# Starting the first layer of a four-layer graph-attention stack behind fewer adjacency masks, and writing its layers out

## The chip, the cores and the metric

The kernel runs on one core of one Trainium2 chip. The metric is the device time of one execution in microseconds (us). The kernel before takes 757.74 us (median of 3 runs, 757.70 to 758.35).

## What is computed

Four graph-attention layers follow each other on the same 4096 nodes with 64 features and the same 4096 x 4096 adjacency matrix `adj` of int32. Each layer computes

```
Wh = x @ W                                  # the third layer has no W
e  = leaky_relu((Wh @ a1)[:, None] + (Wh @ a2)[None, :])
p  = softmax(where(adj > 0, e, -big), axis=1)
x  = layernorm(x + elu(p @ Wh))             # the third layer has no elu
```

## The kernel before

The scores depend on a node i only through s_i = Wh a1 and on a neighbour j only through d_j = Wh a2, and leaky_relu has two slopes. So the softmax sum splits into two masked sums: over neighbours with s_i + d_j positive, and over the others. For each, the weights exp(d_j) or exp(slope d_j) are multiplied into Wh once (`values`), and TensorE sums them under a 0/1 mask in fp8.

A layer has 4 quarters of 1024 rows i (`g`), and a quarter has 16 turns (`c`) of two blocks of 128 neighbours j. In one turn:

- ScalarE makes the comparison s_i + d_j > 0 for the two blocks (`steps`, L1045, 128x1024 each); in the layers after the first VectorE makes one of eight such blocks (L1328);
- VectorE combines it with the adjacency mask into the "positive" edges (L1355) and the "negative" edges (L1360), one instruction each;
- TensorE multiplies them, 16 matmuls for each part (L954).

In the first layer VectorE also makes the masks: each of 128 tiles of 512 KB of int32 (4 quarters x 32 blocks) is loaded by SP's queue (L833) into one of 10 staging places and turned into fp8 by `make_mask` (L1203), which frees its place for the tenth load behind. The masks stay in SBUF for the other layers. `masks_before(turn)` says how many are made when a turn begins: 2 per turn and an advance that is `AHEAD_FIRST` = 22 at the first turn and falls to 8 at turn 60.

Each engine has its own program, and their order is written by hand. In the first quarter of the first layer the values are still being made: VectorE multiplies a group of four blocks (`values`, L1278), ScalarE rounds it to fp16 (`split`, L1083), VectorE makes the rest (`low_part`, L1263); the products of each two turns wait for one group. A constant shift, the maximum of d over all nodes, keeps the exponentials in range: `find_dmax` (L1243) on VectorE, a transpose on TensorE (`spread_dmax`, L870), `find_shift` (L1251), `subtract_shift` (L1256, L1257), and `make_v` on ScalarE (L1068 to L1072). `squares` (L1021) on ScalarE and the W squares (L1056, L891, L1250) only check the range of the values; `row_factors` (L1295 to L1314) reads both.

In the quarters after, the epilogue of the quarter before is spread over the turns: ScalarE empties the positive sums (`evacuate`, L1100, in turn 1), VectorE adds the negative ones (L605), divides, adds, normalises (L615 to L671, with one step on GpSimd, L665), and the next layer's projections are made (L856, L1113, L863, L1017).

The first and the last layer are written out. The two between them are one hardware loop (`Fori`, L785) on TensorE, ScalarE, VectorE and GpSimd, whose semaphore waits compare with register values, each followed by a no-op (`apart`). SP's queue has no such loop.

Of the kernel before, what the change touches and what calls it, by code (L numbers as in the profile page):

```python
# [8 lines left out]
AX_X = mybir.AxisListType.X  # L9
# [8 lines left out]
P = 128  # L18
N = 4096
D = 64  # L20
L = 4
NB = N // P
G = 8
# [8 lines left out]
S_COL, D_COL, H_COL = 0, 1, 2  # L32
# [3 lines left out]
WG = 4  # L36
# [5 lines left out]
NC = NB // CT  # L42
# [2 lines left out]
SRING = 3  # L45
LENT = 7
LENT_FIRST = 4
EARLY_MASKS = (6, 12)
AHEAD_FIRST, AHEAD_LAST, MASKED_AT = 22, 8, WG * NC - 4
VT = 4  # L50
NV = NB // VT
EARLY = 24
# [97 lines left out]
def apart(eng, turn):  # L150

    if not isinstance(turn, int):
        eng.nop(nofuse=True)
# [521 lines left out]
def fast(nc, m, x_in, adjT, ws, wTs, avecs, out):  # L675
    with ExitStack() as ctx:
        def sem(name):
            return ctx.enter_context(nc.semaphore("f_" + name))
# [27 lines left out]

        dmax_ready = sem("dmax_ready")
        dmax_in_psum = sem("dmax_in_psum")
        shift_ready = sem("shift_ready")
        dm_ready = sem("dm_ready")  # L710
        exp_ready = sem("exp_ready")
# [67 lines left out]

            return 2 * l + part  # L780

        def layers(eng, layer):

            layer(0, True, False)
            with eng.Fori(1, L - 1) as l:  # L785
                layer(l, False, False)
            layer(L - 1, False, True)

        def act_tiles(c, first):

# [50 lines left out]
        def _(pe):  # L841
# [38 lines left out]
            for b in range(WB):  # L880
                last = spread(m.proj[:, b, S_COL:S_COL + 1], b // GB, b % GB)
            last.then_inc(i_srow_in_psum, 1)
            pe.wait_ge(i_srow_ready, 1)
            pe.wait_ge(i_proj_ready, G)

            def spread_dmax(l):
                pe.wait_ge(dmax_ready, l + 1)
                apart(pe, l)
                if isinstance(l, int) and l == 0:
                    pe.wait_ge(wsquare_ready, 1)  # L890
                    nc.tensor.matmul(m.ps[:, SETUP_BANK, P:P + (L - 1) * D], m.one[0:D, :].to_broadcast([D, P]),  # L891
                                     w_squares.rearrange("p l n -> p (l n)"), start=True, stop=True, skip_group_check=True)
                spread(dmax, SETUP_BANK, 0).then_inc(dmax_in_psum, 1)

            def spread_next(l, g, half, last_layer):

# [76 lines left out]
            def layer(l, first, last_layer):  # L973
                if first:
                    spread_dmax(l)
                for g in range(WG):
                    for c in range(NC):
                        if g == 0 and c * CT % VT == 0:
                            pe.wait_ge(low_ready, l * NV + c * CT // VT + 1)
                            apart(pe, l)  # L980
                        for part in range(2):
                            products(l, g, c, first, part)
                        if setup(g, first, last_layer):
                            w, at_transpose, _, at_project, _ = setup(g, first, last_layer)
                            source = l - 1 if g == 0 else l
                            if c == at_project:
                                project_setup(source * WG + w, w, source, (l * WG + g) * 2 + 2)
                            if c == at_transpose:
                                transpose_setup(source * WG + w, w, source)
                        if c in SPREAD_AT and not (g == WG - 1 and last_layer):  # L990
                            spread_next(l, g, SPREAD_AT.index(c), last_layer)
                        if g == 0 and c == HSUM_AT:
                            if first:
                                pe.wait_ge(shift_ready, 1)
                            else:
                                pe.wait_ge(proj_ready, l * WG)
                                apart(pe, l)
                            for n in range(G):
                                hs = nc.tensor.matmul(m.ps[:, SETUP_BANK, 0:GB * F], m.ones,  # L999
                                                      m.proj[:, n * GB:(n + 1) * GB, H_COL:],  # L1000
                                                      start=n == 0, stop=n == G - 1)
                            hs.then_inc(hsum_in_psum, 1)
                        if c == TINY_AT[g]:
                            empty_rows(l)
                        if g == WG - 1 and not last_layer and c == DMAX_AT:
                            pe.wait_ge(proj_ready, l * WG + WG - 1)
                            apart(pe, l)
                            spread_dmax(l + 1)

            layers(pe, layer)  # L1010
            pe.wait_ge(bad_ready, 1)
            nc.tensor.matmul(m.ps[:, SETUP_BANK, 0:1], m.ones, bad, start=True, stop=True).then_inc(bad_in_psum, 1)

# [1 line left out]
        def _(act):  # L1015
# [38 lines left out]
                copy_proj(n, n).then_inc(i_proj_ready, 1)  # L1054
            act.wait_ge(wa_ready, 1)
            nc.scalar.activation(w_squares, m.wall[0:D, 1:L, H_COL:], ACT.Square, scale=D ** 0.5).then_inc(wsquare_ready, 1)  # L1056
            for n in range(G):
                act.wait_ge(i_proj_ready, n + 1)
                if n >= 1:
                    act.wait_ge(square_ready, n)  # L1060
                squares(n).then_inc(square_ready, 1)

            def make_v(l, part, first):

# [69 lines left out]
            def layer(l, first, last_layer):  # L1134
                for g in range(WG):
                    early = g == WG - 1 and not last_layer
                    soon = g == 0 or early
                    for c in range(NC):
                        steps(l, g, c, first, last_layer)
                        if g == 0 and first:  # L1140
                            if c == 0:
                                make_v(l, 0, True)
                                split(l, 0, True)
                            if c % 2 == 0 and c // 2 + 1 < NV:
                                split(l, c // 2 + 1, True)
                        if c in SROW_AT and not (g == WG - 1 and last_layer):
# [27 lines left out]
                        if g == 0 and c == NC - 1:  # L1174
                            row_exponentials(l)

            layers(act, layer)
            evacuate(L * WG - 1)
            exponential(nc, act, m, epi, L * WG - 1)
            centered_squares(nc, act, m, epi, L * WG - 1)  # L1180
# [2 lines left out]
        def _(dve):  # L1183
# [49 lines left out]
                nc.vector.tensor_copy(xT_all[:, n * GB // 2 * P:(n + 1) * GB // 2 * P], m.ps[:, n, 0:GB // 2 * P]).then_inc(i_xT_ready[1], 1)  # L1233
            for n in range(EARLY_MASKS[0]):
                make_mask(n)
            dve.wait_ge(i_srow_in_psum, 1)
            nc.vector.tensor_scalar(m.srow[:, 0, :], m.ps[:, 0:2, :].rearrange("p a n -> p (a n)"), K, None, ALU.mult
                                    ).then_inc(i_srow_ready, 1)
            for n in range(EARLY_MASKS[0], EARLY_MASKS[1]):
                make_mask(n)  # L1240

            def find_dmax(blocks):
                nc.vector.tensor_reduce(dmax, m.proj[:, 0:blocks, D_COL], op=ALU.max, axis=AX_X  # L1243
                                        ).then_inc(dmax_ready, 1)

            def find_shift(l):
                dve.wait_ge(dmax_in_psum, l + 1)
                apart(dve, l)
                if isinstance(l, int) and l == 0:
                    nc.vector.tensor_reduce(wsquare, m.ps[:, SETUP_BANK, P:P + (L - 1) * D], op=ALU.max, axis=AX_X)  # L1250
                nc.vector.tensor_reduce(shift, m.ps[:, SETUP_BANK, 0:P], op=ALU.max, axis=AX_X).then_inc(shift_ready, 1)  # L1251
                dve.wait_ge(shift_ready, l + 1)
                apart(dve, l)
# [36 lines left out]
            def row_factors(l):  # L1290
# [10 lines left out]
                if isinstance(l, int) and l == 0:  # L1301


                    nc.vector.tensor_reduce(edge_cases[:, 2:3], m.stats[:, 0:G + 1], op=ALU.max, axis=AX_X)
                nc.vector.tensor_reduce(edge_cases[:, 1:2], dm, op=ALU.min, axis=AX_X).then_inc(row_step, 1)
                dve.wait_ge(row_step, l * ROW + 3)
# [55 lines left out]

            def layer(l, first, last_layer):
                if first:
                    dve.wait_ge(i_proj_ready, G)
                    find_dmax(NB)
                    dve.wait_ge(i_srow_ready, 1)
                    find_shift(l)
                    subtract_shift(slice(0, NB))
                    dve.wait_ge(dm_ready, 1)  # L1370
                    steps(0, 0, 0, True, False)
                    for n in range(EARLY_MASKS[1], AHEAD_FIRST):
                        make_mask(n)
                    values(l, 0, True)
                    values(l, 1, True)
                    low_part(l, 0, True)
                for g in range(WG):
                    early = g == WG - 1 and not last_layer
# [85 lines left out]
                            if c == (NORM_SOON if soon else NORM_AT):  # L1464
                                normalize(nc, dve, m, epi, k, x)

            layers(dve, layer)
            k, x = L * WG - 1, m.x[:, NB - WB:, :]
            combine_sums(nc, dve, m, epi, k, WG - 1, us)
            quotient(nc, dve, m, epi, k, x)  # L1470
# [9 lines left out]
        @block.gpsimd  # L1480
        def _(pool):
            nc.gpsimd.memset(m.ident[:], 0.0).then_inc(zeroed, 1)
            pool.wait_ge(zeroed, 1)
            nc.gpsimd.affine_select(out=m.ident[:], in_=m.ident[:], compare_op=ALU.not_equal, fill=1.0, base=0,
                                    pattern=[[-1, P]], channel_multiplier=1).then_inc(ident_ready, 1)
            pool.wait_ge(const_ready, 1)

            def layer(l, first, last_layer):
                for g in range(WG):
                    if g == 0 and first:  # L1490
                        continue
                    inverse_deviation(nc, pool, m, epi, l * WG + g - 1)

            layers(pool, layer)
            inverse_deviation(nc, pool, m, epi, L * WG - 1)


# [28 lines left out]
```

## Time and profile before

| | before |
|---|---|
| median of 3 runs | 757.74 us |
| profiled execution / its span | 756.82 us / 755.0 us |
| VectorE busy | 609.2 us (81%) |
| TensorE matmul busy | 590.7 us (78%) |
| ScalarE busy | 584.6 us (77%) |
| mean granted TensorE clock | 0.954 |

"Busy" is the time in which an engine has an instruction under way. No engine is busy throughout, so the profile must be read by stages; the page's 40 slices of 18.9 us show VectorE at 9 tenths nearly throughout slices 5 to 12, the first layer, and all three engines between 6 and 9 tenths after it. DMA moves 408 to 411 GB/s in slices 2 to 4 and next to nothing from slice 13 on.

### The profile page before, as it was taken

How to read it: one execution, taken by the hardware profiler on the slowest of the kernel's cores; microseconds unless marked ns; L12 is line 12 of the kernel's file. 1: busy time of each engine (PE TensorE's matmuls, PEld its weight loads, DVE VectorE, ACT ScalarE, POOL GpSimd, SP SyncE). 2: the span in 40 equal slices, each digit the busy share in tenths (PEclk: the TensorE clock that was granted, in tenths of full speed). 3: DMA queues.
4: the chain of work that ended last, by engine and by line, in shares of the span. 5: the costliest groups of instructions: out<-in, count | busy, mean ns of one | idle time of the engine just before them, and what ended most of it. 6: DMA issues, size and time to landing. Idle time of an engine off the chain costs nothing.

```text
span 755.0 us, 22455 instructions
## 1 busy us (share of the span) xinstructions
PE 590.7 (78%) x8696; PEld 551.6 (73%) x8696; DVE 609.2 (81%) x1187; ACT 584.6 (77%) x697; POOL 39.0 (5%) x22
## 2 busy tenths in 40 slices
PE   3247887879787888979796788979787788989890
PEld 3246777768677777979785788969787678989790
DVE  2689999999989878777777877778679978887973
ACT  1447877897779787888889677888889787989960
POOL 0000001010020100000010100000010100000010
PEclk9659999999999999999999999999999999999995
DMA  5999888988660000000000000000000000000000
GB/s 143 411 408 409 295 289 308 366 288 283 211 226 2 3 1 2 3 2 2 3 2 5 2 3 2 3 2 3 2 2 2 2 1 2 17 2 16 2 16 16
DMA packets 27968, 70.88 MB, mean 94 GB/s; under 512 B 11472, under 2 KB 11472, under 8 KB 27856
## 3 DMA queue, kind: packets, MB, share of 16 engines
q1 hardware_dynamic: 27856, 69.37, 26.0%
q8 instruction: 73, 1.20, 0.6%
q14 instruction: 39, 0.32, 0.1%
HBM read 68.31 MB, written 1.05 MB: 92 GB/s over the span
## 4 chain that ended last, share of the span: by engine, by line
PE 27%; DVE 25%; issue 18%; ACT 17%; DMA 5%; POOL 3%; SPq 2%; DVEq 1%; ACTq 1%; POOLq 0%
PE ps L954 21%; ACT steps L1045 14%; DVE edges L1355 6%; DMA stage<-in_adjT_dram 5%; DVE edges L1360 5%; DVE mask L1203 4%; POOL small L665 3%; DVE sums L605 2%; PE ps L999 2%; DVE vals L1263 1%; PE ps L863 1%; DVE sums L621 1%; PE ps L968 1%; DVE sums L615 1%; ACT sums L1100 1%
## 5 line engine op out<-in xcount | busy, mean ns | idle before, releaser
L954 PE MATMUL ps<-vals,edges 128*128 128x130 f16 x8192 | 519.9, 221 | 119.8 <-DVE edges L1355 97.6
L954 PEld LDWEIGHTS ps<-vals,edges 128*128 128x128 fp8e4 x8192 | 486.8, 97 | 152.6 <-issue 91.3
L1045 ACT ACTIVATE steps<-srow,cols 128x1024 fp8e4<-128x1024 f32 x464 | 495.6, 1139 | 9.7 <-DVE cols L1257 8.3
L1355 DVE SCALAR_TENSOR_TENSOR edges<-steps,mask 128x512 uint32<-128x512 uint32 x256 | 175.9, 687 | 54.0 <-ACT steps L1045 45.5
L1360 DVE TENSOR_TENSOR edges<-steps,mask 128x512 uint32<-128x512 uint32 x256 | 175.4, 685 | 1.3 <-PE ps L954 0.9
L665 POOL TENSOR_TENSOR small<-small,halfneg 128x8 f32<-128x8 f32 x16 | 38.3, 2394 | 706.2 <-DVE small L658 706.2
L1203 DVE TENSOR_SCALAR mask<-mask 128x1024 fp8e4<-128x1024 int32 x82 | 56.2, 688 | 5.4 <-DMA mask<-in_adjT_dram 5.2
L1131 ACT ACTIVATE srow<-ps 128x512 f32<-128x512 f32 x30 | 17.9, 596 | 54.6 <-PE ps L870 54.6
L605 DVE SCALAR_TENSOR_TENSOR sums<-ps,cols,sums 128x130 f32<-128x130 f32 x128 | 34.8, 345 | 15.3 <-ACT sums L1100 15.1
L1328 DVE TENSOR_SCALAR steps<-srow,cols 128x1024 fp8e4<-128x1024 f32 x48 | 35.9, 747 | 0.6 <-DVE cols L1257 0.5
L1203 DVE TENSOR_SCALAR mask<-stage 128x1024 fp8e4<-128x1024 int32 x46 | 31.6, 688 | 4.8 <-DMA stage<-in_adjT_dram 4.8
L1100 ACT COPY sums<-ps 128x390 f32<-128x390 f32 (+1 forms) x48 | 18.1, 447 | 12.4 <-PE ps L954 12.4
L1017 ACT COPY proj<-ps 128x264 f32<-128x264 f32 x32 | 11.0, 380 | 18.6 <-PE ps L863 18.2
L671 DVE SCALAR_TENSOR_TENSOR x<-sums,small 128x512 f32<-128x512 f32 x16 | 11.0, 690 | 15.8 <-POOL small L665 15.8
L1113 ACT COPY shared<-ps 128x512 f32<-128x512 f32 x12 | 7.0, 584 | 19.3 <-PE ps L856 19.3
L870 PE MATMUL ps<-ident,proj 128*128 128x128 f32 x128 | 19.8, 281 | 0.0
L968 PE MATMUL ps<-hsum,tiny 1*128 1x195 f32 (+1 forms) x96 | 18.3, 321 | 0.0
L1278 DVE TENSOR_TENSOR stage<-proj,cols 128x260 f32<-128x260 f32 x48 | 17.6, 424 | 0.6
L1083 ACT ACTIVATE vals<-sums 128x520 f16<-128x520 f32 x8 | 5.1, 637 | 16.6 <-DVE sums L1278 16.5
L1083 ACT ACTIVATE vals<-stage 128x520 f16<-128x520 f32 x24 | 15.0, 625 | 2.5 <-DVE stage L1278 2.5
L1263 DVE SCALAR_TENSOR_TENSOR vals<-vals,stage 128x520 f16<-128x520 f16 x24 | 16.6, 694 | 0.0
L968 PEld LDWEIGHTS ps<-hsum,tiny 1*128 1x128 f32 x96 | 15.2, 183 | 1.8
(78 smaller groups left out, 253.8 us busy)
## 6 DMA issues: line engine op xcount, KB each, us to landing
mask<-in_adjT_dram SPq DMA_DIRECT2D x82, 512.0 KB, 6.7
stage<-in_adjT_dram SPq DMA_DIRECT2D x46, 512.0 KB, 6.3
x<-in_x_dram SPq DMA_DIRECT2D x4, 256.0 KB, 4.2
out_dram<-x SPq DMA_DIRECT2D x8, 128.0 KB, 2.5
wall<-in_W_dram SPq DMA_DIRECT2D x6, 16.0 KB, 2.0
sums<-in_a_dram SPq DMA_DIRECT2D x4, 0.5 KB, 2.0
sums<-in_WT_dram SPq DMA_DIRECT2D x3, 16.0 KB, 2.1
```

What stands on the lines that cost most here:

```text
L605: nc.vector.scalar_tensor_tensor(m.sums[:, b, :], m.ps[:, N_BANK + j, n * 2 * F:(n + 1) * 2 * F], us[:, g * WB + b:g * WB + b + 1], m.sums ...
L665: nc.gpsimd.tensor_tensor(m.deviation, m.square_sum, m.halfneg[:], ALU.pow).then_inc(e.rstd_ready, 1)
L954: last = nc.tensor.matmul(sums, m.edges[:, slot, u, b * P:(b + 1) * P], vals[:, t, part::2, :], start=t == 0 and n == 0, stop=t == NB - 1, ...
L968: nc.tensor.matmul(m.ps[:, P_BANK + j, 0:n * 2 * F].rearrange("p (n f) -> p n f", n=n)[:, :, 0:F], m.tiny[0:1, :].to_broadcast([1, P]), m. ...
L1045: last = nc.scalar.activation(m.steps[:, c % TRING, u, :], m.srow[:, g % 2, :], ACT.Relu, scale=-1.0, bias=d_column(g, last_layer)[:, t:t ...
L1083: nc.scalar.activation(vals[:, k * VT:(k + 1) * VT, 0:2, :].rearrange("p t k n -> p t (k n)"), values32(k, first), ACT.Copy, scale=1.0 / L ...
L1100: nc.scalar.copy(m.sums[:, b:b + n, :].rearrange("p b n -> p (b n)"), m.ps[:, P_BANK + j, 0:n * 2 * F]).then_inc(epi.positive_read, 1)
L1203: nc.vector.tensor_scalar(m.mask[:, g, t, :, :].rearrange("p h n -> p (h n)"), stage_of(n), 0, EDGE, ALU.is_gt, ALU.mult, saturate=False). ...
L1263: nc.vector.scalar_tensor_tensor(vals[:, k * VT:(k + 1) * VT, 2:4, :].rearrange("p t k n -> p t (k n)"), vals[:, k * VT:(k + 1) * VT, 0:2, ...
L1328: last = nc.vector.tensor_scalar(m.steps[:, c % TRING, u, :], m.srow[:, g % 2, :], d_column(g, last_layer)[:, t:t + 1], EDGE, ALU.is_lt, A ...
L1355: nc.vector.scalar_tensor_tensor(edges32[:, slot], steps32[:, tslot], EDGE_WORD, mask, ALU.bitwise_xor, ALU.bitwise_and).then_inc(edges_re ...
L1360: nc.vector.tensor_tensor(edges32[:, slot + 1], steps32[:, tslot], mask, ALU.bitwise_and).then_inc(edges_ready, 1)
```

## The change

The first layer begins its edges behind 10 masks, not 22, and the advance then stays near 10 (8 at turn 60, as before). The maximum of d is found behind 4 masks and the shift behind 5; they stood behind 12. Two more masks are made before the values and three behind them. ScalarE makes the exponentials ahead of the first steps, and the eight squares, which it made before the shift, now two at a time behind the steps of turns 0 to 3. The W squares are spread by TensorE behind the shift and reduced in `row_factors`. `layers` becomes a Python loop, so the two middle layers are written out like the others.

```diff
-EARLY_MASKS = (6, 12)
-AHEAD_FIRST, AHEAD_LAST, MASKED_AT = 22, 8, WG * NC - 4
+EARLY_MASKS = (4, 5, 7)
+AHEAD_FIRST, AHEAD_LAST, MASKED_AT = 10, 8, WG * NC - 4
...
-        def layers(eng, layer):
-
-            layer(0, True, False)
-            with eng.Fori(1, L - 1) as l:
-                layer(l, False, False)
-            layer(L - 1, False, True)
+        def layers(layer):
+
+            for l in range(L):
+                layer(l, l == 0, l == L - 1)
...
-            pe.wait_ge(i_srow_ready, 1)
             pe.wait_ge(i_proj_ready, G)
...
+            def spread_wsquare():
+                pe.wait_ge(wsquare_ready, 1)
+                pe.wait_ge(shift_ready, 1)
+                nc.tensor.matmul(m.ps[:, SETUP_BANK, P:P + (L - 1) * D], m.one[0:D, :].to_broadcast([D, P]),
+                                 w_squares.rearrange("p l n -> p (l n)"), start=True, stop=True, skip_group_check=True
+                                 ).then_inc(wsquare_in_psum, 1)
...
                 if first:
                     spread_dmax(l)
+                    spread_wsquare()
+                    pe.wait_ge(i_srow_ready, 1)
...
                             if first:
-                                pe.wait_ge(shift_ready, 1)
+                                pe.wait_ge(wsquare_found, 1)
...
-            for n in range(G):
-                act.wait_ge(i_proj_ready, n + 1)
-                if n >= 1:
-                    act.wait_ge(square_ready, n)
-                squares(n).then_inc(square_ready, 1)
...
+                        if g == 0 and first and c == 0:
+                            make_v(l, 0, True)
                         steps(l, g, c, first, last_layer)
                         if g == 0 and first:
                             if c == 0:
-                                make_v(l, 0, True)
                                 split(l, 0, True)
+                            if c < G // 2:
+                                for n in range(2 * c, 2 * c + 2):
+                                    act.wait_ge(i_proj_ready, n + 1)
+                                    if n >= 1:
+                                        act.wait_ge(square_ready, n)
+                                    squares(n).then_inc(square_ready, 1)
...
             for n in range(EARLY_MASKS[0]):
                 make_mask(n)
...
+            dve.wait_ge(i_proj_ready, G)
+            find_dmax(NB)
             dve.wait_ge(i_srow_in_psum, 1)
             nc.vector.tensor_scalar(m.srow[:, 0, :], m.ps[:, 0:2, :].rearrange("p a n -> p (a n)"), K, None, ALU.mult
                                     ).then_inc(i_srow_ready, 1)
             for n in range(EARLY_MASKS[0], EARLY_MASKS[1]):
                 make_mask(n)
...
+                    dve.wait_ge(wsquare_in_psum, 1)
+                    nc.vector.tensor_reduce(wsquare, m.ps[:, SETUP_BANK, P:P + (L - 1) * D], op=ALU.max, axis=AX_X
+                                            ).then_inc(wsquare_found, 1)
+                    dve.wait_ge(wsquare_found, 1)
...
                 if first:
-                    dve.wait_ge(i_proj_ready, G)
-                    find_dmax(NB)
-                    dve.wait_ge(i_srow_ready, 1)
                     find_shift(l)
                     subtract_shift(slice(0, NB))
                     dve.wait_ge(dm_ready, 1)
                     steps(0, 0, 0, True, False)
-                    for n in range(EARLY_MASKS[1], AHEAD_FIRST):
+                    for n in range(EARLY_MASKS[1], EARLY_MASKS[2]):
                         make_mask(n)
                     values(l, 0, True)
                     values(l, 1, True)
+                    for n in range(EARLY_MASKS[2], AHEAD_FIRST):
+                        make_mask(n)
                     low_part(l, 0, True)
```

## Rows read from the trace of the kernel before

**Rows 1.** Busy time in one stretch, the first layer: length, then PE, PEld, DVE, ACT, POOL.

```profile
45.36:226.00 180.64, 143.18 (x1995) 129.33 (x1996) 171.36 (x318) 143.66 (x160) 11.40 (x3) 0.95 0.86 305
```

**Rows 2.** Waits of VectorE from 45.36 to 226 us: total, times, longest.

```profile
DVE mask L1203 <- DMA stage<-in_adjT_dram: 1.6, 3, 0.8
DVE edges L1355 <- ACT steps L1045: 1.5, 5, 0.4
```

**Rows 3.** Timeline of VectorE up to turn 4: start, length, line, operation, idle time before.

```profile
17.66 0.69 DVE L1203 TENSOR_SCALAR mask<-stage 128x1024 fp8e4<-128x1024 int32 x1 [0.20 <-DMA stage<-in_adjT_dram]
...
24.68 1.22 DVE L1237 TENSOR_SCALAR srow<-ps 128x1024 f32<-128x1024 f32 x1
...
34.31 0.36 DVE L1250 TENSOR_REDUCE stats<-ps 128x1 f32<-128x192 f32 x1 [1.75 <-PE ps L870]
...
39.43 0.69 DVE L1203 TENSOR_SCALAR mask<-mask 128x1024 fp8e4<-128x1024 int32 x1 [0.58 <-DMA mask<-in_adjT_dram]
...
45.36 1.44 DVE L1278 TENSOR_TENSOR sums<-proj,cols 128x260 f32<-128x260 f32 x4
46.83 0.70 DVE L1263 SCALAR_TENSOR_TENSOR vals<-vals,sums 128x520 f16<-128x520 f16 x1
...
48.05 0.69 DVE L1355 SCALAR_TENSOR_TENSOR edges<-steps,mask 128x512 uint32<-128x512 uint32 x1
...
59.66 0.30 DVE L1295 TENSOR_SCALAR cols<-proj,stats,pcur 128x32 f32<-128x32 f32 x1
...
60.81 0.68 DVE L1203 TENSOR_SCALAR mask<-stage 128x1024 fp8e4<-128x1024 int32 x1
61.41 0.69 DVE L1355 SCALAR_TENSOR_TENSOR edges<-steps,mask 128x512 uint32<-128x512 uint32 x1
```

**Rows 4.** Timeline of ScalarE in the same stretch.

```profile
22.31 0.40 ACT L1021 ACTIVATE shared<-proj 128x256 f32<-128x256 f32 x1
...
26.84 0.19 ACT L1021 ACTIVATION_READ_ACCUMULATOR shared<-proj 128x1 f32 x1
35.34 2.19 ACT L1045 ACTIVATE steps<-srow,cols 128x1024 fp8e4<-128x1024 f32 x2 [8.31 <-DVE cols L1257]
...
37.89 0.26 ACT L1072 ACTIVATE cols<-cols 128x64 f32<-128x64 f32 x1
...
53.67 0.64 ACT L1083 ACTIVATE vals<-sums 128x520 f16<-128x520 f32 x1 [2.04 <-DVE sums L1278]
```

**Rows 5.** Timeline of TensorE in the same stretch.

```profile
21.57 1.04 PE L870 MATMUL ps<-ident,proj 128*128 128x128 f32 x8
...
33.72 0.48 PE L870 MATMUL ps<-ident,stats 128*128 128x128 f32 x1
```

**Rows 6.** DMA issues from 17 to 45 us: count, size, median time to landing.

```profile
mask<-in_adjT_dram SPq DMA_DIRECT2D x17, 512.0 KB, 12.1
```

**Rows 7.** ScalarE empties the positive sums (turn 1 of a quarter), one row each.

```profile
239.80 1.10 ACT L1100 COPY sums<-ps 128x390 f32<-128x390 f32 x3
...
287.15 1.15 ACT L1100 COPY sums<-ps 128x390 f32<-128x390 f32 x3 [1.42 <-PE ps L954]
...
409.92 1.12 ACT L1100 COPY sums<-ps 128x390 f32<-128x390 f32 x3
...
460.47 1.15 ACT L1100 COPY sums<-ps 128x390 f32<-128x390 f32 x3 [2.24 <-PE ps L954]
...
581.98 1.11 ACT L1100 COPY sums<-ps 128x390 f32<-128x390 f32 x3
...
628.71 1.15 ACT L1100 COPY sums<-ps 128x390 f32<-128x390 f32 x3 [1.74 <-PE ps L954]
...
700.27 1.11 ACT L1100 COPY sums<-ps 128x390 f32<-128x390 f32 x3
```

**Rows 8.** Chain of waits at the second pass of the loop: start, length, what.

```profile
407.39 2.48 issue
409.87 0.10 DVEq L785
```

More of the change, by code:

```diff
@@ L708, in fast @@
         dmax_in_psum = sem("dmax_in_psum")
+        wsquare_in_psum = sem("wsquare_in_psum")
+        wsquare_found = sem("wsquare_found")
         shift_ready = sem("shift_ready")
@@ L887, in spread_dmax @@
                 pe.wait_ge(dmax_ready, l + 1)
[L888 to L892, printed above, removed]
-                spread(dmax, SETUP_BANK, 0).then_inc(dmax_in_psum, 1)
+                spread(dmax, SETUP_BANK, 0).then_inc(dmax_in_psum, 1)
+            def spread_wsquare():
[4 more added lines that the diff above has]
+                                 ).then_inc(wsquare_in_psum, 1)
             def spread_next(l, g, half, last_layer):
@@ L1008, in layer @@
                             spread_dmax(l + 1)
-            layers(pe, layer)
+            layers(layer)
             pe.wait_ge(bad_ready, 1)
@@ L1175, in layer @@
                             row_exponentials(l)
-            layers(act, layer)
+            layers(layer)
             evacuate(L * WG - 1)
@@ L1235, in _, with find_dmax @@
                 make_mask(n)
+            def find_dmax(blocks):
+                nc.vector.tensor_reduce(dmax, m.proj[:, 0:blocks, D_COL], op=ALU.max, axis=AX_X
+                                        ).then_inc(dmax_ready, 1)
+            dve.wait_ge(i_proj_ready, G)
+            find_dmax(NB)
             dve.wait_ge(i_srow_in_psum, 1)
@@ L1240, in _ @@
                 make_mask(n)
-            def find_dmax(blocks):
-                nc.vector.tensor_reduce(dmax, m.proj[:, 0:blocks, D_COL], op=ALU.max, axis=AX_X
-                                        ).then_inc(dmax_ready, 1)
             def find_shift(l):
@@ L1248, in find_shift @@
                 apart(dve, l)
-                if isinstance(l, int) and l == 0:
-                    nc.vector.tensor_reduce(wsquare, m.ps[:, SETUP_BANK, P:P + (L - 1) * D], op=ALU.max, axis=AX_X)
                 nc.vector.tensor_reduce(shift, m.ps[:, SETUP_BANK, 0:P], op=ALU.max, axis=AX_X).then_inc(shift_ready, 1)
@@ L1465, in layer @@
                                 normalize(nc, dve, m, epi, k, x)
-            layers(dve, layer)
+            layers(layer)
             k, x = L * WG - 1, m.x[:, NB - WB:, :]
@@ L1492, in layer @@
                     inverse_deviation(nc, pool, m, epi, l * WG + g - 1)
-            layers(pool, layer)
+            layers(layer)
             inverse_deviation(nc, pool, m, epi, L * WG - 1)
```

## The prediction

> **What bounds the kernel now.** I read the busy time by stages first. In the first layer VectorE is busy 171.4 of 180.6 us and TensorE and ScalarE 143 each [rows 1]; of the waits that are left to VectorE there, 1.6 us are for loads and 1.5 us for ScalarE [rows 2]. So from its first edges on the first layer is as long as VectorE's list of work, and it can only become shorter if VectorE was idle before it, or has less to do.
>
> Then the timeline of the start, VectorE beside ScalarE and TensorE. Two things are to be seen. Loads pace the masks: mask 0 begins at 17.66 and mask 17 at 39.43 [rows 3], 1.28 us apart, and a load takes 12.1 us to land with ten under way [rows 6]. But VectorE needs only 0.60 us for one (a mask at 60.81, the next instruction at 61.41) [rows 3]. It is idle more than half of each step while 22 masks are waited for, and the first edges come at 48.05. Meanwhile the maximum, the shift and the exponentials, which need nothing but the projections, stand in the same in-order queue behind 12 masks: ScalarE has its projections out at 22.3 and no step before 35.34, after 8.31 us idle [rows 4].
>
> Last, the middle layers. The emptying of the sums in turn 1 of each quarter is a clock that ticks once a quarter [rows 7]. Quarter 0 takes 47.35 us in layer 1 (239.80 to 287.15), 50.55 in layer 2 (409.92 to 460.47), both in the hardware loop, and 46.73 in layer 3 (581.98 to 628.71), written out with the same work but for a copy of weights. Quarters 1 to 3 together take 122.77 us in layer 1 and 121.51 in layer 2, with the same work; between the first pair of ticks that differ lies the turn back to the head of the loop. There the chain of waits has 2.48 us in which VectorE issues nothing, ended by its own queue at the loop's line L785 [rows 8].
>
> **Part 1, the earlier start.** I write out VectorE's new order with these durations; a 0.69 us instruction costs 0.60 in a row of them, and load n is ready at 17.6 + 1.28 n.
>
> Masks 0 to 3 end at 22.15, as now. The maximum needs the last projection copy, also out by 22.3 (the squares begin then [rows 4]): 22.3 to 22.6. The s row follows its transposes, which end at 22.6 [rows 5]: 22.7 to 23.85 (1.22 less overlap [rows 3]). Mask 4: to 24.45. The transpose of the maximum (0.48 [rows 5]) lies beside these two. Shift and subtraction: today ScalarE starts 1.03 us behind the reduction at 34.31 [rows 3, 4], of which 0.27 is the W part that leaves; so ScalarE starts at 24.45 + 0.76 = 25.2, and VectorE makes masks 5 and 6 to 26.35.
>
> ScalarE: exponentials 0.72 (from 35.34 + 2.1 to the end of the 0.26 us at 37.89 [rows 4]) to 25.95; steps 0, 2.1, to 28.05; split 0, 0.55, to 28.6; two squares at 0.60 each (8 from 22.31 to 27.0 [rows 4]) to 29.8; split 1 to 30.35; steps 1 to 32.5; squares to 33.7; steps 2 to 35.8; squares to 37.0; split 2 to 37.55; steps 3 to 39.7; last squares to 40.9; steps 4 to 43.0.
>
> VectorE: values 0 and 1 (1.44 [rows 3]) to 27.8; masks 7 to 9, the last by its load, to 29.8; low part (0.60) to 30.4; turn 0 with masks 10 and 11, which land at 30.5 and 31.75: first edges at 31.1 instead of 48.05, end at 32.95. Turn 1 with masks 12 and 13 to 35.5; low part and values to 36.8; turn 2 to 39.2. Turn 3: mask to 39.8, edges wait for steps 3 until 39.9, end 41.75; low part and values to 43.05; row factors 1.15 (59.66 to 60.81 [rows 3]) with the W reduction, whose bounds are 0.27 (as now) and 0.36 plus a wait on itself; I take 0.4: to 44.6. Turn 4 begins at 44.6; it begins now at 60.81. That is 16.2 us earlier, but with 18 masks made instead of 30. The 12 masks are owed: 12 x 0.60 = 7.2 us, since VectorE has no room for them later. Both versions have made all masks by turn 60, and after it nothing differs. **Gain 9.0 us.**
>
> The covers. The squares cost ScalarE 4.8 us now on the path of steps 1 to 3; by the times above they cost VectorE 0.1 us. If ScalarE were 1 us later per turn than written, VectorE would lose 3 us. The W matmul is beside turn 0. TensorE's wait for the W reduction stands at turn 12, far behind turn 3, so what is queued there never waits. Loads: in a turn of the first quarter VectorE takes 2 masks in 2.4 us and about 0.65 us of values and low part, 3.05 against the loads' 2.56; SP's queue gets its places back at that pace and stays full. In later quarters a bare turn is 2.4 us, 0.16 faster than the loads, 2.6 us over 16 turns, which ten landed tiles cover, and each epilogue gives it back. In the last turns before 60 both versions make the same masks through the last few places, so the 1.6 us for loads [rows 2] stays; its bounds are 0 and double. The 1.5 us for ScalarE [rows 2] were met in turns with one mask; with two in nearly every turn they may go. So part 1 lies between 5 and 11 us.
>
> **Part 2, the layers written out.** Quarter 0 of layers 1 and 2 should take what layer 3's does: 0.62 and 3.82 us less. In quarters 1 to 3 the turn back goes (1.26), and the cost of register waits I take from the one like-for-like pair, 0.62 us a quarter: 6 x 0.62 = 3.7. Bounds of the latter: 0, and above, the 4.7 us by which a quarter of layer 3 (628.71 to 700.27, two of them) is shorter than these, but most of that is the transposes, projections and copies that layer 3 lacks. **Gain 9.4 us**, between 5 and 13. Layer 1 is entered from written-out code already.
>
> The queue's own line in [rows 8] says that the stall is VectorE's sequencer at the branch. The Trainium skill ("Runtime: NRT & Kernel Launch", Instruction fetch mechanics) says that fetch ahead is purely sequential and that a taken branch to a place outside the fetched window must wait for its code. By that rule alone only the one turn back would be saved, 3.2 + 1.26 us, and 4.9 us less would be gained than I forecast; that a written-out stretch is nearly free of such waits it says too, and layer 3's 46.73 us agree.
>
> **Sum.** 756.82 (the profiled execution, 1.82 around its span of 755.0) - 9.0 - 9.4 = 738.4. The median of the runs is 0.92 above that execution: 739.4 us.
>
> **Rivals.**
> 1. Only the turn back costs anything, the register waits being hidden behind the slower engine: part 2 gives 4.5, the time is 744.2. For it: ScalarE and TensorE wait in turns in those layers. Against it: quarter 0 of layer 3 against layer 1. 14%.
> 2. The start gives less: ScalarE's squares and splits chain with VectorE's values, or a mask is late at the first turns. Part 1 is 4 to 5: 743.9. For it: turns 0 to 3 have less than 0.5 us between load, steps and edges. 9%.
> 3. More: the waits for ScalarE and for loads vanish under the denser masks (1.5 and 1.6 [rows 2]), and quarters 1 to 3, whose turns are shorter and so hold more waits for their length, lose 0.9 us each and not 0.62 (1.7 more): 4.8 us more, 734.6. For it: nothing excludes it. Against it: the waits for loads come where both versions do the same. 12%.
> 4. Slower: the written-out code is fetched late. The place is each of the eight quarters of layers 1 and 2, the price a stall like that at 407.39, 2.6 us with the queue's own 0.10 [rows 8]. 8 x 2.6 = 20.8, with the register waits still gone (-4.9) and part 1 kept: 757.7 - 9.0 - 4.9 + 20.8 = 764.6. It decides from 1.7 us a quarter on. Against it: layers 0 and 3 are written out already, and nothing like it is in layer 3's 46.73 us. 3%.
>
> **How the numbers follow.** The forecast, 736 to 743, has 62%; the predicted time is its own. The range 733 to 747 takes in rivals 1 to 3 and most of the bounds (both parts at their lower ends give 747). A difference of 0.2% (1.5 us) is what a measurement of this kernel can tell. All cases but the fourth are faster by more: 95%; within it 2%, slower 3%.
>
> **What would show it.** Right: first edges near 31 us and turn 4 near 44.6; VectorE without waits over 0.5 us from there to turn 60; layer 1's first tick near 230.8; quarter 0 of layer 2 near 46.7; no "issue" piece over 1 us in the chain. Wrong: edges of turns 1 to 3 waiting for ScalarE; more waits for loads in the last quarter of layer 0; TensorE idle at regular steps in layers 1 and 2; quarters 1 to 3 of layer 1 still at 122 us together.

## The result and the profile after

The changed kernel takes 736.34 us (median of 4 runs, 735.87 to 736.90); the kernel before took 757.72 us (median of 4) beside it. The ratio is 0.9721 with a 95% interval of 0.9704 to 0.9738: 21.4 us gone, 18.3 forecast.

The page of the changed kernel: span and busy time.

```profile
span 734.1 us, 20158 instructions
## 1 busy us (share of the span) xinstructions
PE 596.4 (81%) x8696; PEld 554.2 (75%) x8696; DVE 607.4 (83%) x1187; ACT 583.3 (79%) x697; POOL 39.2 (5%) x22
```

Each engine has as many instructions at work as before and nearly the same busy time (VectorE 607.4 against 609.2 us). The work did not shrink; the idle time between did. The 2297 instructions that are gone are register work, no-ops and branches.

Timeline of VectorE at the start, the answer to [rows 3]:

```profile
22.71 0.21 DVE L1243 TENSOR_REDUCE stats<-proj 128x1 f32<-128x32 f32 x1 [0.32 <-ACT proj L1020]
23.17 1.23 DVE L1249 TENSOR_SCALAR srow<-ps 128x1024 f32<-128x1024 f32 x1 [0.25 <-PE ps L870]
...
24.91 0.29 DVE L1257 TENSOR_REDUCE stats<-ps 128x1 f32<-128x128 f32 x1
...
26.82 1.44 DVE L1284 TENSOR_TENSOR sums<-proj,cols 128x260 f32<-128x260 f32 x4
28.18 1.89 DVE L1208 TENSOR_SCALAR mask<-mask 128x1024 fp8e4<-128x1024 int32 x3
29.98 0.70 DVE L1269 SCALAR_TENSOR_TENSOR vals<-vals,sums 128x520 f16<-128x520 f16 x1
30.64 0.69 DVE L1208 TENSOR_SCALAR mask<-stage 128x1024 fp8e4<-128x1024 int32 x1
31.25 0.69 DVE L1365 SCALAR_TENSOR_TENSOR edges<-steps,mask 128x512 uint32<-128x512 uint32 x1
...
44.74 0.68 DVE L1208 TENSOR_SCALAR mask<-mask 128x1024 fp8e4<-128x1024 int32 x1
```

After the row at 23.17, no row up to 44.74 has an idle time in front, shown or not. The first edges are at 31.25 us (48.05 before, 31.1 forecast) and turn 4 begins at 44.74 (60.81 before, 44.6 forecast).

Timeline of ScalarE, beside [rows 4]: exponentials, first steps, last squares.

```profile
25.61 0.23 ACT L1066 ACTIVATE cols<-cols 128x32 f32<-128x32 f32 x1 [2.67 <-DVE cols L1263]
...
26.25 2.17 ACT L1048 ACTIVATE steps<-srow,cols 128x1024 fp8e4<-128x1024 f32 x2
...
40.73 0.19 ACT L1024 ACTIVATION_READ_ACCUMULATOR shared<-proj 128x1 f32 x1
```

All waits of VectorE from 30 to 217 us, beside [rows 2]:

```profile
DVE x L671 <- POOL small L665: 4.6, 3, 1.5
DVE mask L1208 <- DMA stage<-in_adjT_dram: 1.8, 3, 0.9
DVE edges L1365 <- ACT steps L1048: 0.7, 3, 0.3
```

The waits for loads stayed (1.6 before), those for steps halved (1.5 before). The first is as before: 4.6 us for GpSimd's one step of the epilogue. From turn 4 to layer 1's first tick, the same work in both kernels but for the 12 owed masks, the times are 178.99 us (60.81 to 239.80) and 184.28 us (44.74 to 229.02), 5.3 more. VectorE's busy time in it, the third number after the length, rose by 6.7 us and its idle time fell by 1.4:

```profile
60.81:239.80 178.99, 142.74 (x2025) 128.81 (x2025) 169.14 (x310) 145.68 (x164) 11.40 (x3) 0.97 0.78 273
```

```profile
44.74:229.02 184.28, 146.56 (x2025) 130.51 (x2025) 175.83 (x323) 145.48 (x165) 11.40 (x3) 0.96 0.83 300
```

The tick of each quarter, beside [rows 7] (ScalarE empties the positive sums):

```profile
229.02 1.11 ACT L1098 COPY sums<-ps 128x390 f32<-128x390 f32 x3
275.86 1.15 ACT L1098 COPY sums<-ps 128x390 f32<-128x390 f32 x3 [2.70 <-PE ps L955]
...
395.18 1.11 ACT L1098 COPY sums<-ps 128x390 f32<-128x390 f32 x3
441.81 1.15 ACT L1098 COPY sums<-ps 128x390 f32<-128x390 f32 x3 [1.74 <-PE ps L955]
...
560.83 1.11 ACT L1098 COPY sums<-ps 128x390 f32<-128x390 f32 x3
608.29 1.15 ACT L1098 COPY sums<-ps 128x390 f32<-128x390 f32 x3 [2.58 <-PE ps L955]
...
679.85 1.11 ACT L1098 COPY sums<-ps 128x390 f32<-128x390 f32 x3
```

The differences of these rows and of rows 7 divide 20.4 of the 20.9 us by which the span is shorter:

| stretch | before | after | gained | forecast |
|---|---|---|---|---|
| to layer 1's first tick | 239.80 | 229.02 | 10.8 | 9.0 |
| layer 1, quarter 0 | 47.35 | 46.84 | 0.5 | 0.6 |
| layer 1, quarters 1 to 3 | 122.77 | 119.32 | 3.5 | 3.1 |
| layer 2, quarter 0 | 50.55 | 46.63 | 3.9 | 3.8 |
| layer 2, quarters 1 to 3 | 121.51 | 119.02 | 2.5 | 1.9 |
| layer 3, quarter 0 | 46.73 | 47.46 | -0.7 | 0 |
| the rest of layer 3 to 679.85 | 71.56 | 71.56 | 0 | 0 |

### The profile page after: what moved, and what is told of

Same layout as the page of the kernel before. It is cut to its first block, busy times and chain, and to the rows that moved or that the text cites. A ratio compares the mean times of both kernels' runs of the same rounds, so it can differ in the third digit from the quotient of the medians.

```text
span 734.1 us, 20158 instructions
## 1 busy us (share of the span) xinstructions
PE 596.4 (81%) x8696; PEld 554.2 (75%) x8696; DVE 607.4 (83%) x1187; ACT 583.3 (79%) x697; POOL 39.2 (5%) x22
## 4 chain that ended last, share of the span: by engine, by line
DVE 31%; PE 27%; ACT 22%; issue 9%; DMA 4%; POOL 4%; SPq 2%; POOLq 0%; DVEq 0%; ACTq 0%
PE ps L955 22%; ACT steps L1048 18%; DVE edges L1365 7%; DVE mask L1208 7%; DVE edges L1370 6%; DMA stage<-in_adjT_dram 4%; POOL small L665 4%; DVE sums L605 4%; DVE steps L1338 2%; PE ps L1002 1%; PE ps L863 1%; PE ps L969 1%; DVE stage L1284 1%; ACT sums L1098 1%; ACT srow L1129 1%
## 5 line engine op out<-in xcount | busy, mean ns | idle before, releaser
L1365 DVE SCALAR_TENSOR_TENSOR edges<-steps,mask 128x512 uint32<-128x512 uint32 x256 | 176.2, 688 | 46.1 <-PE ps L955 19.9
L1020 ACT COPY proj<-ps 128x264 f32<-128x264 f32 x32 | 11.0, 381 | 21.4 <-PE ps L863 21.1
L969 PE MATMUL ps<-hsum,tiny 1*128 1x195 f32 (+1 forms) x96 | 18.3, 321 | 0.0
L856 PE MATMUL ps<-ident,x 128*128 128x128 f32 x64 | 12.0, 318 | 5.3 <-DVE x L671 4.0
```

Of the source, the lines that this page charges most:

```text
L969: nc.tensor.matmul(m.ps[:, P_BANK + j, 0:n * 2 * F].rearrange("p (n f) -> p n f", n=n)[:, :, 0:F], m.tiny[0:1, :].to_broadcast([1, P]), m. ...
L1365: nc.vector.scalar_tensor_tensor(edges32[:, slot], steps32[:, tslot], EDGE_WORD, mask, ALU.bitwise_xor, ALU.bitwise_and).then_inc(edges_re ...
```

## The experiments

The medians of the kernel before beside them were 757.45 to 758.09 us. Where a profile is quoted, "ticks" are the starts of ScalarE's emptying rows.

**1. The layers written out alone.** The kernel before with

```diff
-            layer(0, True, False)
-            with eng.Fori(1, L - 1) as l:
-                layer(l, False, False)
-            layer(L - 1, False, True)
+            for l in range(L):
+                layer(l, l == 0, l == L - 1)
```

> The kernel before with its layers written out and nothing else changed. Theory (two independent parts): the start is as before (first edges at 48.05 us), the first layer's quarters end at the ticks of before (97.2, 144.4, 190.3, 239.8), and the middle layers give what they give in the changed kernel: 0.51 + 3.45 + 3.92 + 2.49 us by its ticks, so 757.7 - 10.4 = 747.3 us, or 748 if layer 3 again loses 0.7. Rival (the loop is cheap, most of the gain is the start's): 753 us or more. Rival (the parts depend on each other: writing out pays only behind the earlier start): the ticks of layers 1 and 2 stay those of before.

Measured: 748.21 us, ratio 0.9881 (0.9865 to 0.9897), 9.5 us less. The first layer's ticks are those of before within 0.1 us (97.29, 144.44, 190.38, 239.86), and layers 1 and 2 take 332.2 us between their first tick and layer 3's, against 342.2 before. Layer 3's first quarter takes 47.59 us, so this is the theory's case of 748. Both rivals fall.

**2. The earlier start alone.** The changed kernel with the four lines of the loop back in.

> The changed kernel with the hardware loop put back around the two middle layers. Theory: first edges at 31.3 us, layer 1's first tick at 229.0, and from there the periods of before: 757.7 - 10.8 = 746.9 us. The sum of this gain and that of the written-out layers alone is the whole gain of 20.4 us within 1.5. Rival (the earlier start is given back in the first layer, 12 owed masks and ScalarE's squares): 750 us or more.

Measured: 747.27 us, ratio 0.987 (0.9853 to 0.9886), 10.4 us less. The first edges are at 32.32, layer 1's first tick is at 229.94, and layers 1 and 2 take 342.6 us. The two parts alone give 9.5 + 10.4 = 19.9 us, both together 21.4 with about 1.3 of uncertainty on each: they add.

**3. The early shift, but 22 masks ahead.**

```diff
-AHEAD_FIRST, AHEAD_LAST, MASKED_AT = 10, 8, WG * NC - 4
+AHEAD_FIRST, AHEAD_LAST, MASKED_AT = 22, 8, WG * NC - 4
```

> The changed kernel, maximum and shift behind 4 and 5 masks as there, but again 22 masks ahead of the first edges. Theory (what is gained is VectorE's idle time while loads land, and it is gained by doing edges in it): the last of the 22 masks lands at 44.8 us, first edges near 46, 2 us earlier than in the kernel before because the values are made in the gaps; 736.3 + 9 to 736.3 + 10 = 745.5 us. Rival (the early shift itself is what pays): below 740 us.

Measured: 746.92 us, 10.6 us more than the changed kernel. Its timeline of VectorE shows what is bought back:

```profile
42.84 0.69 DVE L1208 TENSOR_SCALAR mask<-mask 128x1024 fp8e4<-128x1024 int32 x1 [0.59 <-DMA mask<-in_adjT_dram]
44.11 0.69 DVE L1208 TENSOR_SCALAR mask<-stage 128x1024 fp8e4<-128x1024 int32 x1 [0.58 <-DMA stage<-in_adjT_dram]
45.40 0.69 DVE L1208 TENSOR_SCALAR mask<-stage 128x1024 fp8e4<-128x1024 int32 x1 [0.60 <-DMA stage<-in_adjT_dram]
46.01 0.69 DVE L1269 SCALAR_TENSOR_TENSOR vals<-vals,sums 128x520 f16<-128x520 f16 x1
46.68 0.69 DVE L1208 TENSOR_SCALAR mask<-stage 128x1024 fp8e4<-128x1024 int32 x1
47.29 0.69 DVE L1365 SCALAR_TENSOR_TENSOR edges<-steps,mask 128x512 uint32<-128x512 uint32 x1
```

A mask each 1.28 us and 0.6 us of idle time in each: the load's pace, with ScalarE long ready. By the program's order the shift has to be early for the edges to fill these gaps (no run has few masks and a late shift), but by itself it gives next to nothing: with 22 masks ahead the first edges are at 47.3, 0.8 us before those of the kernel before and not the 2 expected, and the time is 1.3 us below experiment 1's, with overlapping intervals.

**4. The squares back ahead of the exponentials.** In ScalarE's program:

```diff
+            for n in range(G):
+                act.wait_ge(i_proj_ready, n + 1)
+                if n >= 1:
+                    act.wait_ge(square_ready, n)
+                squares(n).then_inc(square_ready, 1)
...
-                            if c < G // 2:
-                                for n in range(2 * c, 2 * c + 2):
...
```

> The changed kernel with ScalarE's eight squares put back ahead of the exponentials, right behind the projection copies. Theory: they run from 22.9 to 27.7 us, the exponentials start 2.1 us later than in the changed kernel (27.7, not 25.6), VectorE waits about 1.6 us for them before its first values, and the steps of turns 1 to 3 come earlier, which gives at most 0.2 us back: 736.3 + 1.5 = 737.8 us. Rival (the masks that VectorE waits for anyway cover it): 736.3 us, first edges still at 31.3.

Measured: 736.27 us, 0.1 less than the changed kernel; the theory's 737.8 was wrong. In its profile the squares ended at 25.57, when the shift came, since the projections had come out early:

```profile
20.69 0.36 ACT L1059 ACTIVATE shared<-wall 64x192 f32<-64x192 f32 x1
20.95 0.40 ACT L1024 ACTIVATE shared<-proj 128x256 f32<-128x256 f32 x1
...
25.48 0.18 ACT L1024 ACTIVATION_READ_ACCUMULATOR shared<-proj 128x1 f32 x1
25.57 0.21 ACT L1071 ACTIVATE cols<-cols 128x32 f32<-128x32 f32 x1
```

In the profile of the changed kernel the row at 20.69 stands at 22.57, behind 32 projection matmuls that took 5.37 us and here 3.77. So this profile doesn't show what the squares cost when the projections are late, and over the runs no gain of their move is seen. Its first edges are not at the rival's 31.3 us either but at 32.89, and it isn't the squares that delay them: VectorE waits for the load of a mask.

```profile
30.95 0.69 DVE L1207 TENSOR_SCALAR mask<-mask 128x1024 fp8e4<-128x1024 int32 x1 [1.54 <-DMA mask<-in_adjT_dram]
...
32.89 0.68 DVE L1364 SCALAR_TENSOR_TENSOR edges<-steps,mask 128x512 uint32<-128x512 uint32 x1
```

**5. Each middle layer in a loop of its own that runs once.**

```diff
-            for l in range(L):
-                layer(l, l == 0, l == L - 1)
+            layer(0, True, False)
+            for n in range(1, L - 1):
+                with eng.Fori(n, n + 1) as l:
+                    layer(l, False, False)
+            layer(L - 1, False, True)
```

> The changed kernel with each of the two middle layers in a hardware loop of its own that runs once: the semaphore waits compare with registers and are followed by no-ops as before, but no engine goes back to the head of a loop. Theory (the turn back costs about 4.5 us, the waits about 0.6 us a quarter): quarters 1 and 2 of layers 1 and 2 take 39.9 and 39.35 us as in the loop (39.1 and 38.7 written out), quarter 0 of layer 2 about 47.3 and not 50.5, together 736.3 + 4 to 736.3 + 6 = 741.3 us. Rival (only the turn back costs): 736.3. Rival (a loop costs by its entry, once or twice): 747.

Measured: 737.59 us. It doesn't separate what it was to separate: the program has 20182 instructions, 24 more than the changed kernel and not the 2297 of the loop, so the no-ops are not in it, and the loop of one pass must have been built with a constant in place of its register. Quarters 1 and 2 are those of the changed kernel (39.1 and 38.6), and layers 1 and 2 take 332.0 us where it takes 331.8. It shows only that no cost is seen of a loop's shell without register waits and without a turn back: the 1.3 us between the medians lie within the intervals.

**6. The no-ops kept.** The changed kernel with a flag that is set in layers 1 and 2:

```diff
-    if not isinstance(turn, int):
+    if not isinstance(turn, int) or NOOPS[0]:
         eng.nop(nofuse=True)
...
+                NOOPS[0] = l in (1, 2)
                 layer(l, l == 0, l == L - 1)
+                NOOPS[0] = False
```

> The changed kernel, written out and with constants in its waits, but with the no-op behind every wait of the two middle layers kept. Theory (the cost per wait is the no-op, an instruction more between the wait and the work): quarters 1 and 2 at 39.9 and 39.35 us, 736.3 + 3 to 736.3 + 5 = 740.5 us. Rival (the cost is in computing and comparing register values): 736.3 to 737.5, the quarters at 39.1 and 38.7.

Measured: 742.71 us, ratio 0.979 (0.9773 to 0.9806), 6.4 us more than the changed kernel. One quarter of layer 1, first in this kernel, then in the changed one:

```profile
277.66 1.15 ACT L1103 COPY sums<-ps 128x390 f32<-128x390 f32 x3 [2.21 <-PE ps L960]
317.40 1.13 ACT L1103 COPY sums<-ps 128x390 f32<-128x390 f32 x3
```

```profile
275.86 1.15 ACT L1098 COPY sums<-ps 128x390 f32<-128x390 f32 x3 [2.70 <-PE ps L955]
314.98 1.13 ACT L1098 COPY sums<-ps 128x390 f32<-128x390 f32 x3
```

39.74 us with the no-ops, 39.12 without, 39.91 in the loop of experiment 2. So the no-op behind the wait makes most of the waits' cost in this quarter (0.62 us of 0.79), and 0.17 is left for computing and comparing the register value; in the quarter after it nothing is left (39.35 with the no-ops, 39.33 in the loop). Over layers 1 and 2 the no-ops take 338.8 - 331.8 = 7.0 us, and what is then left to the loop (342.6 - 338.8) is 3.8 us; 1.7 and 1.8 of it lie at the turn back, in quarter 3 of layer 1 (43.78 against 42.12) and quarter 0 of layer 2 (50.29 against 48.47). By the medians of the runs the two parts are 6.4 and 4.6 us.

**7. Eight masks ahead.** `AHEAD_FIRST` = 8 in place of 10.

> The changed kernel with 8 masks ahead of the first edges, not 10. Theory (from 23 us on VectorE has no idle time left, so moving two more masks behind the first edges moves nothing else): first edges up to 1.2 us earlier, the first layer's last tick within 0.5 us of 229.0, total 736.3 us. Rival (the fewer masks ahead the better, as from 22 to 10, 0.75 us per mask): 734.8 us. Rival (the advance is needed against the loads): 737.5 or more, with waits of VectorE for loads in the first turns.

Measured: 735.28 us, ratio 0.9697 (0.9681 to 0.9714). It is 1.1 us below the changed kernel, and the two intervals overlap. The first edges are at 30.28 us, and layer 1's first tick, at 228.43, is 0.6 us earlier than in the changed kernel, but 1.4 to 1.7 earlier than in experiments 2, 5 and 6 (229.81 to 230.11), whose first layer is the changed kernel's. From 22 to 10 a mask less ahead gave 0.9 us; here it is between 0.3 and 0.9, so it isn't shown whether the gain of this edit is used up. The theory's "same" and the first rival are not told apart; the second rival falls.

**8. Twelve masks made twice.** In `make_mask`:

```diff
+                if n in range(52, 76, 2):
+                    nc.vector.tensor_scalar(m.mask[...], stage_of(n), 0, EDGE, ...).then_inc(made_once, 1)
+                    dve.wait_ge(made_once, (n - 52) // 2 + 1)
```

> The changed kernel with 12 of the 128 masks (every second of the tiles 52 to 74, in turns 21 to 32 of the first layer) made twice, each waiting for the first making. Theory (VectorE's list bounds the first layer, so a mask moved into it is owed at its full price): 12 x 0.61 and a wait of 0.1 each, 8.5 us later at layer 1's first tick; total 736.3 + 8.5 = 744.8. Rival (there is slack in the first layer that takes in added masks): less than 4 us more, 740 or below.

Measured: 743.25 us, 6.9 more. Quarters 1 and 2 of the first layer together take 102.8 us, 6.6 more than in the changed kernel. An added making holds VectorE for 0.71 us, its 0.60 and 0.11 of the wait on itself:

```profile
110.24 0.68 DVE L1210 TENSOR_SCALAR mask<-mask 128x1024 fp8e4<-128x1024 int32 x1
110.95 0.69 DVE L1213 TENSOR_SCALAR mask<-mask 128x1024 fp8e4<-128x1024 int32 x1
```

Twelve are 8.5 us, as the theory has it, and 6.6 to 6.9 of them show, about eight tenths. One wait that took some in can be named: VectorE waits for GpSimd two times, 3.1 us, and not three times, 4.6. The 12 masks that the change itself puts off are owed at less still: 5.3 us of 7.2.

**9 and 10. Masks on ScalarE.** 16 (or 8) of the masks of the second and third quarter are made there:

```diff
+                                if n in ACT_MASKS:
+                                    act.wait_ge(adj_loaded[adj_slots[n][0]], 16 * loads_in_slot(n))
+                                    nc.scalar.activation(m.mask[...], stage_of(n), ACT.Copy, scale=EDGE, ...
+                                                         ).then_inc(masked_act, 1)
```

> The changed kernel with 16 of the 128 masks (every fourth of the tiles 33 to 93) made by ScalarE as twice the adjacency value, behind its steps about three turns before they are used; that is the same mask for an adjacency of 0 and 1. Theory (the first layer is as long as VectorE's list): VectorE saves 16 x 0.60 = 9.6 us; ScalarE, busy 143 of 180 us there, takes 16 x 1.1 = 17.6 more and stays below VectorE's time; at least two thirds of it show: 736.3 - 6.5 to 736.3 - 9.6, about 728.5 us, layer 1's first tick at 221. Rival (ScalarE's list becomes the bound where the epilogues' copies wait for TensorE): 733 or more, with waits of VectorE for steps in the middle quarters.

Measured: 733.53 us, ratio 0.9696 (0.9672 to 0.9719), 2.8 less than the changed kernel by the medians, with intervals that just overlap. The theory's 728.5 was wrong, and layer 1's first tick is at 225.85 and not at 221.

> The same with 8 masks on ScalarE (every eighth of the tiles 33 to 89). Theory: half of the gain of the 16, 8 x 0.60 = 4.8 us at most: 732 us. Rival (ScalarE is the bound soon): the same time as with 16.

Measured: 736.06 us, 0.3 less. Quarters 1 and 2 are 1.1 us shorter (48.57 + 46.55), so the theory's 732 was wrong too; the rival's "the same time as with 16" isn't told apart by the intervals. Of the 9.6 us that VectorE was relieved of with 16 masks, quarters 1 and 2 became 4.5 us shorter (46.96 + 44.75 against 48.43 + 47.75). VectorE's waits from 44 to 217 us with 16 masks on ScalarE say where the rest is:

```profile
DVE x L672 <- POOL small L666: 4.6, 3, 1.5
DVE edges L1387 <- ACT steps L1058: 3.5, 5, 1.4
DVE sums L606 <- ACT sums L1108: 2.8, 2, 1.4
DVE mask L1226 <- DMA stage<-in_adjT_dram: 2.7, 2, 1.5
```

Steps and emptied sums are late 6.3 us in all, where the changed kernel has 0.7, and loads 2.7 where it has 1.8: with half of VectorE's relief the next two bounds are met, as the rival had it. With 16 masks on ScalarE it is the fastest kernel here by its median, though not clear of experiment 7, and its mask holds only for an adjacency of 0 and 1.

## Why the prediction was right

**VectorE's list bounds the first layer.** Right, and with less reserve than it sounds. Adding 8.5 us to the list costs 6.6 to 6.9 (8), and making it wait for loads again costs 10.6 us (3). But taking 9.6 us off it in two quarters gives 4.5 there (9): ScalarE and the loads are close behind.

**The schedule of the start.** Right to 0.2 us at both marks, turn 0 and turn 4, in the profile of the changed kernel. It was built from durations in a row and from the loads' pace alone. That it is so close is luck: in the profiles of experiments 2, 5 and 6, with the same start, the first edges are at 31.31 to 32.32 us and turn 4 at 44.98 to 45.71, as the loads landed later. The sign that VectorE would have no wait over 0.5 us up to turn 60 wasn't met: besides the waits for GpSimd, up to 1.5 us long, one for a load took 0.9. The squares' place was rightly judged as nearly free, but the reason was weaker than written: in some runs they would be free in their old place too (4).

**The owed masks.** This is the term that was mis-sized. 12 masks are owed between turn 4 and layer 1's first tick, as said, but that stretch became 5.3 us longer and not 7.2; in experiments 2, 4 and 6 it is 184.2 to 184.4 us too, and 185.1 in 5. So the gain to that tick was 10.8 us and not 9.0. The sum took it that VectorE had no room for the masks and kept its small waits. Its busy time rose by 6.7 us, and its idle time fell from 9.85 to 8.45. Of the named waits, those for steps went from 1.9 to 1.0 us and three others (0.4, 0.4 and 0.3) went, while those for loads rose from 1.0 to 1.8. That is the third rival's mechanism for ScalarE at part of its price; what it said of loads did not come. In the other profiles the tick is at 229.8 to 230.6 us, near the 230.8 named, because a later start and cheaper owed masks offset each other.

**The layers written out.** Right, 10.4 against 9.4 us in layers 1 and 2, and 9.5 by the runs alone (1). (The sum written out gives 739.3 and not 739.4 us, which changes nothing.) The term for the waits, 0.62 us a quarter from one pair, is 0.79 in quarter 1 of both layers (39.91 to 39.12). It was called the cost of register waits; it is for the greater part the no-op behind them (6). The term for the turn back, 4.5, is 3.5 to 3.8 by the profiles.

The sentence of the Trainium skill ("Runtime: NRT & Kernel Launch", Instruction fetch mechanics) on the taken branch, that it must wait for its code, goes with these 3.5 us at the one turn back; no run here shows that they are the fetch of code. What the first rival made of it, that nothing else is saved, is refuted: 736.3 against its 744.2 us. Late code, the fourth rival, isn't seen: the longest piece of "issue" in the chain of waits is 0.81 us, apart from one of 23.94 us near the end in both kernels. That one is no stall: the chain is on GpSimd there, which has nothing to do, while the other engines work.

**What was not in it:** layer 3's first quarter, 0.7 us longer with unchanged code, of which the last section speaks.

## What to carry to other kernels

Where an engine waits at a fixed pace for loads, look in its in-order queue for later work that needs none of them, and move that work ahead together with everything that releases it; then count what was put off at its full price as the worst case, and look how much of it the later stage's waits take in (here a quarter of it). Read the gain of a few microseconds at the start from more than one profile. In a hand-ordered kernel a hardware loop costs twice: once at each turn back, and at each wait if a no-op goes with it. Here the second was the greater part, 7.0 us against 3.8.

## What was unexpected of the hardware

**The same code at two clocks.** The head of quarter 0 has the same pattern in layers 2 and 3 of the changed kernel: TensorE idle for 1.99 us, 16 matmuls, 16 more that are not shown, and 32 matmuls some 3 us behind the first 16. TensorE there, in layer 2 and in layer 3:

```profile
395.79 1.08 PE L955 MATMUL ps<-vals,edges 128*128 128x130 f16 x16 [1.99 <-ACT sums L1098]
...
399.91 2.01 PE L955 MATMUL ps<-vals,edges 128*128 128x130 f16 x32 [0.86 <-DVE edges L1365]
...
561.43 1.08 PE L955 MATMUL ps<-vals,edges 128*128 128x130 f16 x16 [1.99 <-ACT sums L1098]
...
565.55 3.65 PE L955 MATMUL ps<-vals,edges 128*128 128x130 f16 x32 [0.52 <-DVE edges L1365]
```

2.01 us and 3.65 us for the same 32 matmuls. The busy time of the two stretches (the last numbers: granted clock, DMA share, GB/s) shows why:

```profile
400.00:406.00 6.00, 4.19 (x68) 3.98 (x69) 5.90 (x11) 3.60 (x5) 0.00 (x0) 1.00 0.00 1
...
566.00:572.00 6.00, 6.00 (x72) 5.86 (x71) 5.90 (x11) 2.01 (x4) 0.00 (x0) 0.69 0.00 0
```

In the first the granted clock is 2.4 GHz throughout, in the second it is at 1.2 GHz for part of the time. The rows before each stretch don't say why: both show the same idle 1.99 us. Quarter 0 then takes about 46.7 us or 47.5, a step of 0.9 us that falls now on one layer, now on another: layer 3's is 46.73, 47.46, 47.59, 46.72, 46.62 and 46.61 us in the kernel before, the changed one and experiments 1 to 4, all with the same code there. A difference of 1 us between two such kernels is not yet the effect of an edit.

**The start too.** With the same code up to the first edges, mask 0 began at 17.59 to 18.92 us and the first edges at 31.25 to 32.32 in the profiles of the changed kernel and of experiments 2, 5, 6 and 8. The 32 projection matmuls differ as well: 4.94 us in the profile before, 5.37 in the one after and 3.77 in that of experiment 4. But the first edges don't follow them. Experiment 4 has the shortest and its edges, at 32.89, are the latest, for VectorE stood 1.54 us waiting for a load. With an order of work that follows the loads closely, the first microseconds differ by over 1 us from run to run.
